# A replanned order of units, moved buffers and loads, and identity products on TensorE in a two-group fusion block

**Trace summary.** The page is one execution under the profiler, slowest core; times in us unless marked ns, Lnnn a source line. Parts: engine busy times, 40 slices in busy tenths (PEclk is TensorE's granted clock), DMA queues, the critical chain, the costliest instruction groups (busy, mean ns, idle before and its releaser), DMA issues.

```text
span 372.8 us, 4856 instructions; the slowest of 8 cores (365.9 to 372.8 us)
## 1 busy us (share of the span) xinstructions
PE 303.3 (81%) x1758; PEld 221.5 (59%) x1758; DVE 231.6 (62%) x410; ACT 168.3 (45%) x345; POOL 82.8 (22%) x71
## 2 busy tenths in 40 slices
PE   3796468673684995895987989986999999999997
PEld 2664234221252662553564856665888888879996
DVE  1635979779969578999467382385362502487571
ACT  1128473795412421570235107517587051486760
POOL 0150335543527325351102020002000101100000
PEclk9989588879685899898569999995899999999999
DMA  7925688885371323230000000000042020022230
GB/s 193 244 83 63 140 170 166 146 159 167 66 198 46 62 62 62 33 63 0 2 0 3 0 0 2 0 2 0 15 157 65 0 63 3 0 78 94 65 88 24
DMA packets 15652, 25.94 MB, mean 70 GB/s; under 512 B 1864, under 2 KB 12276, under 8 KB 15628
## 3 DMA queue, kind: packets, MB, share of 16 engines
q1 hardware_dynamic: 15628, 25.63, 29.6%
HBM read 25.12 MB, written 0.51 MB: 69 GB/s over the span
## 4 chain that ended last, share of the span: by engine, by line
PE 57%; DVE 21%; ACT 7%; DMA 6%; issue 5%; POOL 3%; SPq 0%; DVEq 0%; ACTq 0%; POOLq 0%
PE P L539 14%; DVE ring L1139 7%; PE P L544 6%; PE P L545 5%; PE P L606 5%; DMA bc<-state_rows 4%; DVE P L1130 4%; DVE mf L1186 2%; PE P L743 2%; PE P L767 2%; PE P L768 2%; PE P L766 2%; POOL ring L1268 2%; PE P L691 2%; DMA pT<-in_patches 2%
## 5 line engine op out<-in xcount | busy, mean ns | idle before, releaser
L606 PE MATMUL P<-ring,ident 128*128 128x462 f32 (+1 forms) x128 | 64.2, 634 | 30.0 <-POOL ring L1268 30.0
L1268 POOL TENSOR_TENSOR ring<-ring,bc 128x846 f32<-128x846 f32 x32 | 58.5, 1828 | 84.6 <-DVE P L1130 77.2
L1139 DVE TENSOR_TENSOR_SCAN ring<-abar,P 128x852 f32<-128x852 f32 x32 | 61.6, 1925 | 0.7
L606 PEld LDWEIGHTS P<-ring,ident 128*128 128x128 f32 x128 | 25.7, 218 | 56.9 <-POOL ring L1268 42.5
L776 ACT ACTIVATE abar<-dt,negA 128x282 f32<-128x282 f32 x96 | 43.2, 522 | 26.7 <-DVE ring L1139 23.0
L1130 DVE TENSOR_TENSOR P<-zu,bc 128x846 f32<-128x846 f32 x32 | 33.5, 1048 | 7.1 <-DMA bc<-state_rows 4.7
L776 ACT ACTIVATE ge<-P,vec 128x282 f32<-128x282 f32 x48 | 24.2, 510 | 20.1 <-PE P L747 20.0
L1247 POOL TENSOR_TENSOR sm<-sm,half 128x6 f32<-128x6 f32 (+1 forms) x8 | 9.5, 1189 | 105.9 <-DVE sm L949 46.0
L539 PE MATMUL P<-ew,ge 128*128 128x192 f32 (+1 forms) x144 | 25.3, 329 | 0.1
L539 PEld LDWEIGHTS P<-ew,ge 128*128 128x128 f32 (+1 forms) x144 | 20.3, 161 | 3.6 <-issue 1.0
L1186 DVE TENSOR_REDUCE mf<-P 71x6 f32<-71x846 f32 (+1 forms) x16 | 15.8, 1029 | 9.6 <-PE P L655 9.6
(11 more groups left out here) (191 smaller groups left out, 624.1 us busy)
## 6 DMA issues: line engine op xcount, KB each, us to landing
bc<-state_rows SPq DMA_DIRECT2D x32, 282.0 KB, 5.4
ew<-in_ew SPq DMA_DIRECT2D x6, 768.0 KB, 4.8
ew<-in_ew SPq DMA_DIRECT2D x6, 576.0 KB, 4.0
w_mw<-in_mw SPq DMA_DIRECT2D x1, 768.0 KB
pT<-in_cw SPq DMA_DIRECT2D x2, 288.0 KB, 3.7
w_mw<-in_mw SPq DMA_DIRECT2D x1, 576.0 KB
w_wgf<-in_wgf SPq DMA_DIRECT2D x1, 512.0 KB, 7.5
w_wup<-in_wup SPq DMA_DIRECT2D x1, 512.0 KB, 8.1
```

The lines of the kernel that those rows point to most:

```text
L606: last = mm(P[:, bank + i, 0:MD * GB * (cols.stop - cols.start)], ident[:, :], h[:, :, cols], start=(k == 0), stop=(k == S - 1))
L1139: T.tensor_tensor_scan(ring[:, j % NRING, :], abar[:, j % NABAR, :], bx_in_psum(), 0.0, ALU.mult, ALU.add).then_inc(s_h.sem, 1)
L1268: Q.tensor_tensor(v, v, b_or_c(j, 1), ALU.mult).then_inc(s_hc.sem, 1)
```

**Timings so far.**

| | before |
|---|---|
| time, median of 3 runs | 381.4 us (373.36 to 382.82) |
| profiled execution: its time, its span | 374.57 us, 372.8 us |
| TensorE busy | 303.3 us (81%) |
| VectorE busy | 231.6 us (62%) |
| ScalarE busy | 168.3 us (45%) |
| GpSimd busy | 82.8 us (22%) |
| chain that ended last | TensorE 57%, VectorE 21%, ScalarE 7%, DMA 6%, issue 5% |

**Computes.**

```python
def reference(x, txt, ...):
    h = patches(x) @ conv_w + conv_b + pos_emb       # 64 tokens of 192
    h = concatenate([h, txt], axis=1)                # 141 tokens a sample
    h = h + mamba_block(layernorm(h))                # rmsnorm, selective scan, silu FFN
    h = h + attention_block(layernorm(h))            # 12 heads, MLP, 4 experts (top 2)
    return h
...
    def selective_scan(z, ...):                      # 384 channels x 16 states
        dt_in, Bm, Cm = split(z @ W_xproj.T)
        dt = softplus(dt_in @ W_dt.T + b_dt)
        A_bar = exp(dt[..., None] * A)
        Bx = (dt * z)[..., None] * Bm[:, :, None, :]
        h = associative_scan(comb, (A_bar, Bx), axis=1)   # h = A_bar * h + Bx
        return einsum('blds,bls->bld', h, Cm) + D_skip * z
```

**Modification.** All four orders are new. The loads of later weights are spread over later steps, those of the experts too. The buffers `cs` and `inverse` of the attention's division lie in `gf`, the feed-forward's buffer, and no longer in the memory of the scans. A's `m1`, `m2` and fourth transpose use the PSUM ring of the other kinds. `h0w` and `h1x` are units of GpSimd of their own. `MEANWHILE` puts 36 products of the identity by itself ahead of seven units; they write the bank that the unit then overwrites, and stand ahead of the unit's own waits. Some waits between the groups are added.

```diff
-BEHIND = {3: ("attn", ["place", "split"]), 4: ("attn", ["wqk"]), 5: ("attn", ["wv", "pick", "mb2"]), 6: ("attn", ["wo"]),
-          7: ("mlp", ["mw1"]), 9: ("mlp", ["mw2"]), 10: ("mlp", ["gw", "eb2", "earlier"])}
+BEHIND = {3: ("attn", ["place", "split"]), 5: ("attn", ["wqk"]), 7: ("attn", ["wv", "pick", "mb2"]), 9: ("attn", ["wo"]),
+          S + 1: ("mlp", ["mw1"]), S + 3: ("mlp", ["mw2"]), S + 4: ("mlp", ["gw", "eb2", "earlier"])}
...
-        ring = kind in ("sum_s", "m1", "m2", "gate", "cbt", "b2", "e1", "eo") or (kind == "tr" and k >= 3)
+        ring = kind in ("sum_s", "gate", "cbt", "b2", "e1", "eo") or (kind == "tr" and k == 4)
+        ring = ring or (g == G - 1 and (kind in ("m1", "m2") or (kind == "tr" and k == 3)))
...
     PE_: in_order(
-        "A.conv B.conv A.tr A.z*3 B.tr A.xp A.dt*3 B.z*2 A.sum_s B.z A.sum_s*3 B.xp A.sum_s*3 B.dt*3 A.sum_s*9 "
-        "A.wout*3 B.sum_s*2 A.tr B.sum_s A.gu*2 B.sum_s A.gu*2 B.sum_s*2 A.dn*3 B.sum_s*3 A.tr A.qp*3 A.v A.qk "
-        "B.sum_s A.qk*5 B.sum_s A.qk*4 B.sum_s A.qk*2 A.v*2 A.S A.v B.sum_s A.S*2 B.sum_s A.S*5 A.mt A.pl B.sum_s "
-        "A.mt A.S2*2 B.sum_s A.S2*2 A.pl B.wout*3 A.ctx A.S2*4 B.tr A.sum B.gu*4 A.ctx B.dn A.sum B.dn*2 A.ow*3 "
-        "A.tr B.tr A.m1 B.qp*3 B.v B.qk*2 A.m1 B.qk*4 A.m1 B.qk*5 A.m1 B.qk B.v*2 B.S B.v A.m1 B.S*2 A.m1 B.S "
...
+        "A.conv B.conv A.tr A.z*3 B.tr A.xp A.dt*3 B.z*3 B.xp A.sum_s B.dt*3 A.sum_s*15 A.wout*3 B.sum_s*3 A.tr "
+        "A.gu*2 B.sum_s A.gu*2 B.sum_s*2 A.dn*3 B.sum_s*3 A.tr A.v*4 A.qp*3 B.sum_s*2 A.qk*7 B.sum_s A.qk*5 "
+        "B.sum_s A.S*2 B.sum_s A.S B.sum_s A.S*2 B.sum_s A.mt A.S A.pl A.S A.S2*4 A.S A.ctx A.mt B.wout A.sum "
+        "A.pl B.wout*2 A.S2*4 A.ctx B.tr A.sum B.gu A.ow*3 B.gu*3 A.tr B.dn*3 A.m1*5 B.tr A.m1 B.qp A.m2 B.qk*4 "
...
     DVE_: in_order(
...
-        "B.rec B.bx A.S B.rec B.bx A.S*7 B.rec A.pl B.y A.w1 A.pl B.wout A.w1 B.wout*2 B.norm B.scale A.sum "
...
+        "A.qp*3 B.rec B.bx B.rec B.bx B.rec A.S*5 B.y A.S A.pl A.S A.w1*2 A.S B.wout A.sum A.pl B.wout*2 B.norm "
...
+MEANWHILE = {
+    ("ctx", 0, 1): 3, ("gu", 0, 0): 4, ("tr", 0, 1): 7, ("tr", 0, 2): 5, ("v", 0, 0): 4, ("wout", 0, 0): 11,
+    ("xp", 1, 0): 2}
...
+        cs, inverse = (cut(gf[:, :, :].rearrange("p a n -> p (a n)"), MC * L * i, MC, L) for i in range(2))
...
-        inverse = at(places["second_hi"], "inverse", 128, MC, L, dtype=F32)
...
-                        first_layer(0, 0)
-                    elif j == S - 2:
-                        second_layer(0, 0)
-                    elif j == S + NBC:
-                        first_layer(1, 1)
-                    elif j == S + NBC + 1:
-                        second_layer(1, 1)
+                    elif j in (S + 5, S + 8):
+                        first_layer((j - S - 5) // 3, (j - S - 5) // 3)
+                    elif j in (S + 7, S + 10):
+                        second_layer((j - S - 7) // 3, (j - S - 7) // 3)
...
                 bank = bank_of(item)
+                for _ in range(MEANWHILE.get(item, 0)):
+                    mm(P[:, bank, 0:128], ident[:, :], ident[:, :], start=True, stop=True)
...
                 elif kind == "gu":
+                    if g and k == 0:
+                        act.wait_ge(s_wd.sem, s_wd.at(g - 1))
+                        act.wait_ge(s_ctx.sem, s_ctx.at(g - 1))
```

More of the change, by code:

```diff
@@ L152 @@
     PE_: in_order(
-        "A.conv B.conv A.tr A.z*3 B.tr A.xp A.dt*3 B.z*2 A.sum_s B.z A.sum_s*3 B.xp A.sum_s*3 B.dt*3 A.sum_s*9 "
-        "A.wout*3 B.sum_s*2 A.tr B.sum_s A.gu*2 B.sum_s A.gu*2 B.sum_s*2 A.dn*3 B.sum_s*3 A.tr A.qp*3 A.v A.qk "
-        "B.sum_s A.qk*5 B.sum_s A.qk*4 B.sum_s A.qk*2 A.v*2 A.S A.v B.sum_s A.S*2 B.sum_s A.S*5 A.mt A.pl B.sum_s "
-        "A.mt A.S2*2 B.sum_s A.S2*2 A.pl B.wout*3 A.ctx A.S2*4 B.tr A.sum B.gu*4 A.ctx B.dn A.sum B.dn*2 A.ow*3 "
[5 rows of a table removed]
-    ACT_: in_order(
-        "A.tr A.z*3 B.tr A.xp A.dt*3 A.dtend A.dec*2 B.z*2 A.dec*2 B.z A.dec B.acc A.dec B.acc A.dec B.acc B.xp "
-        "A.dec*2 B.dt A.dec B.dt A.dec B.dt A.dec*3 B.dtend A.dec*2 A.setup*2 B.dec*6 A.tr B.dec A.gu B.dec A.gu "
[5 rows of a table removed]
@@ L170 @@
-    DVE_: in_order(
[L171 to L175, removed]
-        "B.rec B.bx A.S B.rec B.bx A.S*7 B.rec A.pl B.y A.w1 A.pl B.wout A.w1 B.wout*2 B.norm B.scale A.sum "
[L177 to L180, removed]
+        "A.conv B.conv A.tr A.z*3 B.tr A.xp A.dt*3 B.z*3 B.xp A.sum_s B.dt*3 A.sum_s*15 A.wout*3 B.sum_s*3 A.tr "
@@ new lines @@
+        "A.gu*2 B.sum_s A.gu*2 B.sum_s*2 A.dn*3 B.sum_s*3 A.tr A.v*4 A.qp*3 B.sum_s*2 A.qk*7 B.sum_s A.qk*5 "
+        "B.sum_s A.S*2 B.sum_s A.S B.sum_s A.S*2 B.sum_s A.mt A.S A.pl A.S A.S2*4 A.S A.ctx A.mt B.wout A.sum "
[5 rows of a table added]
+    ACT_: in_order(
+        "A.tr A.z*3 B.tr A.xp A.dt*3 A.dtend A.setup B.z A.dec B.acc B.z A.dec B.z A.dec B.acc B.xp B.acc A.dec*3 "
+        "B.dt A.dec B.dt*2 A.dec B.dtend A.dec*3 A.setup A.dec*5 B.dec*7 A.tr B.dec A.gu*2 B.dec A.gu B.dec A.gu "
+        "B.dec*3 A.tr B.dec A.v*3 B.dec A.qp*2 A.v A.qp B.dec A.qk*12 A.w1 A.mt A.w1 A.S2*4 A.ctx A.mt A.S2*4 "
[3 rows of a table added]
@@ new lines @@
+    DVE_: in_order(
+        "A.conv A.norm A.scale B.conv A.x1 B.norm B.x1 B.scale A.z*3 A.dt*3 A.dtend A.bx B.z A.rec A.bx B.z*2 "
+        "A.rec A.bx A.rec A.bx A.rec A.bx A.rec A.bx A.rec A.bx A.rec A.bx B.dtend A.rec A.bx A.rec A.bx A.rec "
+        "A.bx A.rec A.bx A.rec A.bx A.rec A.bx A.rec A.bx A.rec A.bx A.rec B.bx B.rec B.bx B.rec A.y B.bx A.wout "
+        "B.rec A.wout B.bx A.wout A.norm B.rec A.scale B.bx B.rec B.bx B.rec A.gu*2 B.bx B.rec A.gu B.bx A.gu "
+        "B.rec A.dn B.bx A.dn B.rec A.dn B.bx A.norm B.rec A.scale B.bx A.x3 B.rec B.bx B.rec B.bx B.rec B.bx "
+        "A.qp*3 B.rec B.bx B.rec B.bx B.rec A.S*5 B.y A.S A.pl A.S A.w1*2 A.S B.wout A.sum A.pl B.wout*2 B.norm "
+        "B.scale A.sum B.gu A.ow*3 B.gu*3 B.dn*3 B.norm B.scale B.x3 B.qp A.m2*3 A.norm B.qp*2 A.scale B.S*3 A.xs "
+        "A.gate B.S*2 A.top B.pl B.S A.cbt A.b2*3 B.S*2 A.w1 B.pl B.sum A.eo*3 A.w1 B.sum A.eo*2 B.ow*3 A.eo "
+        "B.m2*3 B.norm B.scale A.eo*3 B.xs A.eo B.w2 B.gate A.eo B.gl*2 B.top B.gl A.eo B.cbt B.gl*2 B.b2 B.gl "
+        "B.b2*2 B.w2 B.gl*5 B.eo B.gl B.eo B.w1 B.eo*2 B.w1 B.gl*5 B.eo B.gl B.eo B.w2 B.gl*5 B.eo B.gl B.eo B.w2 "
+        "B.eo*4"),
@@ L181 @@
     POOL_: in_order(
-        "A.norm B.norm A.acc A.hc*16 B.hc*2 A.norm B.hc*7 A.norm B.hc*7 B.norm*2 A.x5 A.norm B.x5 B.norm")}
+        "A.norm B.norm A.acc A.hc*16 B.hc*3 A.norm A.h0w B.hc*6 A.norm B.hc*7 B.norm B.h0w A.x5 B.norm A.norm "
+        "A.h1x B.x5 B.norm B.h1x")}
 PLACES = place_banks()
+MEANWHILE = {
+    ("ctx", 0, 1): 3, ("gu", 0, 0): 4, ("tr", 0, 1): 7, ("tr", 0, 2): 5, ("v", 0, 0): 4, ("wout", 0, 0): 11,
+    ("xp", 1, 0): 2}
 class Signal:
@@ L228, in norms, with cut @@
             return [signal(f"{name}_{k}", per) for k in range(5)]
+        def cut(mem, at, n, width):
+            return mem[:, at:at + n * width].rearrange("p (a b) -> p a b", a=n)
         W = {n: sb("w_" + n, 128, *WEIGHTS[n]) for n in WEIGHTS}
@@ L279, in early_fusion_program @@
         comb = sbs("comb", 128, NT, NEXP)
-        def cut(mem, at, n, width):
-            return mem[:, at:at + n * width].rearrange("p (a b) -> p a b", a=n)
         def aligned(place):
@@ L294, in early_fusion_program @@
                  ("x_hi", G, (2, N), F32R), ("x_lo", G, (2, N), F32R), ("twice", G, (NT, 128), F32), ("x_all", G, (N,), F32),
-                 ("combT", 1, (N,), F32), ("cs", 1, (MC, L), F32), ("gr", 1, (2, NT, NEXP * NEXP), F32)]
-        later, places, o = {}, {}, aligned(scans_at)
+                 ("combT", 1, (N,), F32), ("gr", 1, (2, NT, NEXP * NEXP), F32)]
+        later, o = {}, aligned(scans_at)
         for name, n, shape, dtype in parts:
             later[name] = []
-            places[name] = o
             for k in range(n):
@@ L303, in early_fusion_program @@
         assert o <= scans_end
-        ge_hi, second_hi, first_hi, x_hi, x_lo, twice, x_all = (later[n] for n, _, _, _ in parts[:-3])
-        combT, cs, gr = later["combT"][0][0:NEXP, :], later["cs"][0], later["gr"][0]
-        inverse = at(places["second_hi"], "inverse", 128, MC, L, dtype=F32)
+        ge_hi, second_hi, first_hi, x_hi, x_lo, twice, x_all = (later[n] for n, _, _, _ in parts[:-2])
+        combT, gr = later["combT"][0][0:NEXP, :], later["gr"][0]
         first_lo, second_lo = ([at(aligned(ew_at) + 4 * EW * slot + 4 * o, f"{name}_{slot}", 128, *shape) for slot in range(2)]
@@ L638, in _ @@
                 elif kind == "v":
+                    if k == 0:
+                        pe.wait_ge(e_tr[2].sem, e_tr[2].at(g))
+                        pe.wait_ge(s_load["attn"].sem, 16 * len(LOADS["attn"]))
                     sample, kh = divmod(k, 2)
@@ L881, in _ @@
                 elif kind == "qp":
+                    if g and k == 0:
+                        act.wait_ge(s_qk.sem, s_qk.at(g - 1))
```

(28 more changed lines are left out.)

**Estimate beforehand.** VectorE was taken to set the pace to about 180 us, then TensorE to 373 us. Terms of 4, 2 and 3 us summed to 9 us off the profiled 374 us: 365 us predicted, range 355 to 376.

**Effect.** Run time went down by 3.2%.

The changed kernel takes 361.39 us (median of 4 runs, 361.16 to 361.72). The ratio to the kernel before is 0.9675, with a 95% interval of 0.9652 to 0.9698: about 12 us less. Runs in which the cores of one die ran disturbed are left out of every ratio here, so that a ratio can differ from the quotient of two medians; of the kernel before these were two of four (381.4 and 382.82 us), and the other two took 373.36 and 373.77 us.

What follows compares the result with a forecast made beforehand.

Steps and rivals of the forecast that it cites:

- VectorE sets the pace: Up to about 180 us: 32 state-scan steps, each a 1.05 us product and a 1.93 us scan, fill 95 us.
- The later loads: In A's scans: later weight loads take traffic away; of 4.7 us of waits for B and C rows, 4 us counted.
- The identity products: Ahead of A's layers: they raise the clock; 2 us over feed-forward and attention entry, nothing or a small loss at output projection.
- The moved buffers: Behind the scans: division buffers leave the scans' memory, so A's first context product precedes B's output projection; 3 us expected.
- Less idle time and less loss by the clock behind the scans: TensorE in 180 to 200 and 240 to 260 us: of 7.8 us idle and some 7 us clock loss, 3 us back.
- The strongest way to the other side: Behind the last B scan: TensorE waits about 8 us for A's eight score maxima; kernel takes 383 us; slower given 0.14.

**Why the prediction came out right, and where its reasons did not.**

The forecast was 365 us with a range of 355 to 376, and the kernel took 361.39 us. The direction and the range held. That the sum of 9 us comes near the some 12 us measured is luck: it left out the main term, worth some 9 us by itself, and of its three terms only the one of the loads shows in the times.

The main cause is the four engines' new orders in one stretch, between the output projection of group A and that of group B, where VectorE runs B's 16 scan steps and A's layers are slotted between them. With those orders alone put into the old kernel it took 365.51 us against 373.92 us, a ratio of 0.9761 (0.9728 to 0.9795), or some 9 of the some 12 us; the later loads gave most of the rest. With all new orders, moved buffers and the new PSUM ring, but no new loads and no identity products, the ratio was 0.9747 (0.9716 to 0.9778). Each engine takes its units in order. In the old kernel VectorE stood before layers of A that were not ready, with a step of B's scan behind them; on the slowest core it was idle for 13.97 us of that stretch, and for 2.52 us after the change. In medians of the cores this idle time was 13.0 us in the old kernel, 11.6 with VectorE's order alone changed, which gained no time, 6.6 with three engines' orders (ratio 0.9914) and 3.7 with all four (0.9761).

On this the Trainium skill, in "Perfetto Trace Analysis", section "Tensor Engine Instruction (MATMUL, LD_WEIGHTS)", says that ScalarE, VectorE and GpSimd are "strict FIFO". The traces agree: with three engines' orders changed and GpSimd's old, a product on GpSimd started at 113.14 us, straight behind a root for which the engine had stood idle for 3.95 us, though the VectorE product that it waits for had ended at 108.56 us.

The orders paid together. With VectorE's order alone changed the kernel took 377.96 us against 375.08 us: VectorE then waited 3.49 and 2.13 us for TensorE's sums. With TensorE's, ScalarE's and VectorE's orders it took 372.37 us against 375.22 us, since GpSimd still put a norm's root ahead of a product that TensorE needed, and TensorE waited 4.80 us. With GpSimd's order as well it took 365.51 us. The new orders around that stretch, with those of TensorE, ScalarE and VectorE in it put back, gave 376.93 us against 375.22 us. Other sets of the four were not run, so it stays open whether all four are needed.

Point by point:

- That VectorE sets the pace up to about 180 us, with 32 scan steps that fill 95 us: right. But the prediction took from the page only the idle time ahead of the products, 7.1 us with 4.7 us for the rows. VectorE's idle time from the first product to the end of the last scan was 22.37 us on the slowest core (143.26 us less 120.89 us busy), and 11.4 us of it stood ahead of A's units, spread over lines that the page does not sum up. That this larger part could go is the step that the prediction left out: with the new orders but without new loads and identity products VectorE's idle time in the stretch of B's scans fell from 13.97 to 4.07 us on the slowest cores, and the kernel gained 9.4 us.
- The later loads, 4 us: right in kind, and near in size. With the loads put back the ratio rose from 0.9675 to 0.9769, 3.5 us, and the wait for the rows from 1.5 to 6.0 us; without identity products the same step was 2.0 us, within the noise.
- The identity products, 2 us for the layers and nothing at A's output projection because the gap there was 1.30 us: not shown in the time, and wrong as to the place. Without them the kernel took 362.98 us against 361.39 us, with overlapping intervals. The 1.30 us and the 4.96 us for eighteen matmuls were those of one core; on four of the eight cores of the old kernel the same matmuls took 3.28 us. Eleven products took 2.45 us, as long as the gap of 2.50 us that stood there without them, and made the projection take 3.31 us on every core, where without them it took 3.28 us on four and 4.9 us on four. Where it had been fast, they helped gate and up instead, 0.64 us a row for 1.15 us. In the median of the cores B's scans gained 1.6 us by the products.
- The moved buffers, 3 us behind the scans by letting A's first context product run before B's output projection: the mechanism was not there. With the buffers put back the context product still ran first; in the old kernel TensorE's order had put it behind. The kernel then took 364.29 us, with an interval that holds the changed kernel's ratio, so a gain of the buffers is neither shown nor excluded.
- Less idle time and less loss by the clock behind the scans: the idle time fell, but not by the buffers, and the clock did not rise. From the end of B's output projection to the end TensorE was idle for 12.8 us before, 8.3 us after, 7.8 us with the old buffers, 13.6 us with only the four orders of B's scans changed and 14.0 us with only the orders around them changed (medians of the cores). The length of this stretch fell from 177.5 to 174.8 us, and not at all on the slowest core (177.52 and 177.48 us): there TensorE was busy for 170.21 instead of 164.46 us, at a granted clock of 0.94 instead of 0.97.
- The strongest way to the other side, score maxima behind the last scan that keep TensorE and B's output projection waiting: in part. From the start of B's last scan to the end of that projection took 27.2 us instead of 16.4 us (medians of the cores). But from the end of the last scan TensorE was idle for 3.68 us there on the slowest core, not 8, at a clock of 0.67 against 0.62 before, and B's scans took 63.7 instead of 83.3 us, so the projection ended sooner all the same. ScalarE did wait for A's division ahead of B's gate and up (4.43 us idle), but with the old buffers, without that wait, it came to them no more than 0.4 us sooner after the projection.

**What to carry to other kernels.**

Where engines take their work in order and one of them paces a stretch, add up its idle time over the whole stretch by windows, not only the idle time shown ahead of its largest groups, and look for ready work that stands behind a unit that waits. Move it in the orders of all engines that take part: here one engine's order alone only handed its wait to the next. Read an effect of TensorE's clock on all cores: one core showed eighteen matmuls at 4.96 us, and on half of the cores they took 3.28 us. The 36 products that only keep the clock up made the layers behind them run fast on every core and shortened B's scans by 1.6 us; in the time of the kernel nothing of it could be measured.

**What the runs showed of the hardware that was not expected.**

Cores that run the same program differ by more than most parts of the change are worth. In the changed kernel the eight spans lie between 352.2 and 359.7 us, and two core groups part between 180 and 200 us; the last stretch, from the end of B's output projection, takes 172.5 us on three cores and 177.5 us on three others. Core 0, with a span of 352.7 us, by windows:

```profile
180.00:200.00 20.00, 17.16 (x138) 12.62 (x137) 11.01 (x25) 5.77 (x10) 4.25 (x7) 1.00 0.00 1
```

The slowest core had a clock of 0.70 in the same window, and from the end of B's output projection to the start of A's attention output it took 14.23 us where core 0 took 10.87 us. In the 20 us ahead of it core 0 had 0.74 and the slowest core 0.62, so that neither had been at the higher level throughout. Three of the 36 identity products lie in this window and did not make the cores alike. What parts the cores was not found.

Work on GpSimd may hold VectorE. In the old kernel three scalings that take 1.18 us in the changed one took 2.84 us, while a product ran on GpSimd from 114.85 to 116.66 us; in the chain VectorE goes on at 116.70 us. Here VectorE's row and GpSimd's row of the kernel before:

```profile
114.39 2.84 DVE L965 TENSOR_SCALAR hn<-xa,sm 128x192 f32<-128x192 f32 x3
```

```profile
114.85 1.81 POOL L1268 TENSOR_TENSOR ring<-ring,bc 128x846 f32<-128x846 f32 x1
```

The Trainium skill, in "SBUF — State Buffer", section "Terms", says that VectorE and GpSimd share a pair of ports, which one of them holds for a whole instruction while the other is fully blocked. These rows agree with that; no run here tried it by itself. The change did not do away with it. In the changed kernel three scalings of one line took 0.92 us while GpSimd stood idle, and three others of that line 2.46 us beside a product:

```profile
133.91 0.92 DVE L985 TENSOR_SCALAR hn<-h,mv,sm 128x192 f32<-128x192 f32 x3
...
135.71 2.46 DVE L985 TENSOR_SCALAR xa<-h,mv,sm 128x192 f32<-128x192 f32 x3
```

```profile
135.93 1.84 POOL L1300 TENSOR_TENSOR ring<-ring,bc 128x846 f32<-128x846 f32 x1 [2.37 <-DVE P L1152]
```

Not every VectorE instruction shows it: the scan that started at 90.92 us took its usual 1.93 us beside a GpSimd product that ran from 91.03 to 92.85 us.
